# Two attention layers in one kernel: another order of the second layer's lead-in, and one Q projection as rounded products

**Profiler page.** How to read it: one execution, slowest core, us unless ns; L and a number is a source line. 1 busy time by engine, 2 the same in 40 slices (tenths; PEclk the granted TensorE clock), 3 DMA queues, 4 the chain that set the end, 5 groups by cost and what they waited for, 6 DMA issues and landing times.

```text
span 171.0 us, 3633 instructions; the slowest of 8 cores (169.7 to 171.1 us)
## 1 busy us (share of the span) xinstructions
PE 161.6 (94%) x1209; PEld 103.4 (60%) x1212; DVE 115.5 (68%) x241; ACT 106.7 (62%) x207; POOL 54.4 (32%) x92
## 2 busy tenths in 40 slices
PE   7899989989999899999989999999999999999993
PEld 2466658646435587667644454455446757788993
DVE  5935679674785799988688998940152777555940
ACT  3055445866889667564778888888992439554610
POOL 7831303872541213330000013069380670014000
PEclk9999999999999999999999999999999999999999
DMA  5671433497000001448370694800000000000001
GB/s 133 156 196 32 171 73 124 99 184 240 24 4 11 9 0 17 167 97 206 96 160 4 139 237 185 243 6 2 0 4 0 0 0 4 0 2 4 0 4 61
DMA packets 8737, 13.23 MB, mean 77 GB/s; under 512 B 560, under 2 KB 5104, under 8 KB 8720
## 3 DMA queue, kind: packets, MB, share of 16 engines
q1 hardware_dynamic: 8720, 13.00, 29.3%
HBM read 10.15 MB, written 2.62 MB: 75 GB/s over the span
## 4 chain that ended last, share of the span: by engine, by line
PE 75%; DVE 7%; DMA 6%; ACT 6%; issue 3%; SPq 0%; POOL 0%; ACTq 0%; DVEq 0%; POOLq 0%
PE PS L940 14%; PE PS L903 8%; PE PS L814 7%; PE PS L861 6%; PE PS L698 4%; PE PS L891 4%; DMA xT<-in_xT 4%; PE PS L795 3%; PE PS L770 3%; PE PS L802 3%; PE PS L722 3%; PE PS L872 3%; PE PS L845 3%; DMA QK<-mrow 3%; PE PS L832 2%
## 5 line engine op out<-in xcount | busy, mean ns | idle before, releaser
L1185 DVE TENSOR_REDUCE na_half<-PS 128x2 f32<-128x1024 f32 x32 | 38.6, 1223 | 4.5 <-PE PS L861 4.0
L1105 ACT ACTIVATE prob<-PS 128x512 f32<-128x512 f32 x64 | 34.4, 597 | 5.2 <-PE PS L903 4.9
L940 PE MATMUL PS<-prob,Vst 128*32 128x256 f32 (+2 forms) x384 | 31.1, 407 | 0.2 <-ACT prob L1105 0.2
L1103 ACT ACTIVATE prob<-PS 77x512 f32<-77x512 f32 x32 | 17.6, 589 | 4.9 <-PE PS L891 4.2
L814 PE MATMUL PS<-parts,selects 128*128 128x512 f32 (+2 forms) x72 | 17.3, 366 | 1.0 <-DVE parts L1133 0.7
L1005 ACT ACTIVATE parts<-PS,first 128x512 fp32r<-128x512 f32 (+2 forms) x12 | 7.1, 591 | 17.4 <-PE PS L698 9.2
L1366 POOL CAST mp<-na 128x16 fp32r<-128x16 f32 (+1 forms) x12 | 2.7, 226 | 47.3 <-issue 25.0
L903 PEld LDWEIGHTS PS<-Qh,QK 64*128 64x128 f32 x128 | 9.9, 185 | 11.1 <-ACT prob L1105 8.3
L903 PE MATMUL PS<-Qh,QK 64*128 64x256 f32 x128 | 16.0, 326 | 0.5 <-issue 0.5
L861 PE MATMUL PS<-QK,Qh 64*128 64x512 f32 x64 | 14.4, 441 | 0.4 <-DVE na_half L1185 0.2
L940 PEld LDWEIGHTS PS<-prob,Vst 128*32 128x32 f32 (+1 forms) x384 | 8.0, 108 | 9.9 <-issue 5.5
(11 more groups left out here) (137 smaller groups left out, 301.6 us busy)
## 6 DMA issues: line engine op xcount, KB each, us to landing
k_rows<-parts SPq DMA_DIRECT2D x6, 256.0 KB
QK<-k_rows SPq DMA_DIRECT2D x4, 384.0 KB, 5.8
late<-in_late SPq DMA_DIRECT2D x5, 256.0 KB, 5.0
xT<-in_xT SPq DMA_DIRECT2D x2, 512.0 KB, 5.5
X<-in_x SPq DMA_DIRECT2D x2, 512.0 KB, 5.8
xT<-in_w SPq DMA_DIRECT2D x2, 512.0 KB, 7.9
w<-in_w SPq DMA_DIRECT2D x1, 1024.0 KB, 7.1
w_sa<-in_saw SPq DMA_DIRECT2D x1, 768.0 KB, 5.5
```

The source lines that it names most:

```text
L940: ins = mm(out, weight, moving, start=(kt == 0), stop=(k != 1 or kt == KT - 1))
L1103: ins = act_fn(prob0[0:CTX, u % 2, n, :], ps[0:CTX, :], ACT.Exp, scale=SCALE)
L1105: ins = act_fn(prob1[:, u % PROBS1, n:QUAD:2, :], ps.rearrange("p (h t) -> p h t", h=2), ACT.Exp, scale=SCALE)
L1185: return vec.tensor_reduce(na_half[:, g % 2, tb, :, n, tile], ps.rearrange("p (s k) -> p s k", s=2), AX.X, ALU.max, negate=True)
```

**Timings so far.**

- time before, median of 3 runs: 172.97 us (172.85 to 173.05)
- profiled execution, its own time: 172.95 us
- its span on the slowest core: 171.0 us
- granted TensorE clock: 0.999 to 1.0 on all cores
- TensorE busy in the span: 161.6 us (94%)
- VectorE, ScalarE, GpSimd busy: 115.5, 106.7, 54.4 us
- chain that ended last: 75% TensorE, 7% VectorE, 6% transfers, 6% ScalarE

**Reference program.**

```python
# layer 0: cross-attention, x is (2, 1024, 256), ctx is (2, 77, 256)
Q = x @ Wq + bq; K = ctx @ Wk + bk; V = ctx @ Wv + bv
x = merge_heads(softmax(Q K^T / 4) V) + x
# layer 1: decoder block
qkv = layernorm1(x) @ sa_in_w.T + sa_in_b          # q, k, v
x = x + merge_heads(softmax(q k^T / 4) v) @ sa_out_w.T + sa_out_b
x = x + cross_attention(layernorm2(x), ctx) @ co_w.T + co_b
x = x + gelu(layernorm3(x) @ w1.T + b1) @ w2.T + b2
```

**Modification.** In layer 0 a plan entry pair `x0high`/`x0low` splits block 0 of x, and the second projection `("q0", 0, 1)` takes six fp32r products in place of two fp32 ones. In the lead-in of layer 1 `out0` of the last unit and `x1` go ahead of the last products of `q1` and `k1`; `v1` 0 goes ahead of `rq1` 0; `v1` 5 and 6 move ahead by one maximum each; `maxes[4]` moves behind score unit 3, which is then followed by two maxima; `rq1` 3 goes behind score unit 0; `rows1` of the second group of heads goes one unit later. Banks of PSUM for the lead-in follow that (`SPARE1`).

```diff
--- before.py
+++ after.py
@@ -58,7 +58,8 @@
 MAXES1 = QUAD * OT
 RING, SBANKS = 4, 3
 LATE0 = 6
-LEAD1 = 5
+LEAD1 = 4
+DOUBLE1 = 3
 PROBS1 = 4
 WIDE1 = UNITS1 - 13
 PVBANK = RING + SBANKS
@@ -75,7 +76,7 @@
 TAIL.update({("ta2", t, c): RING + 2 * c for t in range(OT) for c in range(KC)})
 TAIL.update({("tp2", n // 4, n // 2 % 2, n % 2): RING + (0, 2, 1)[n % 3] for n in range(8)})
 TAIL.update({("up", f): (RING, RING + 2, 2, 3)[f % 4] for f in range(FC)})
-SPARE1 = (2, 3, RING, RING + 1, RING + 2, PVBANK, RING + 1, PVBANK)
+SPARE1 = (3, 2, RING, RING + 1, PVBANK, RING + 1)
 
 
 C_BQ0, C_BK0, C_SAQ, C_SAK, C_CQ, C_CK, C_G1, C_B1, C_G2, C_B2, C_G3, C_B3, C_SAV, C_CV, C_F1 = range(0, 30, 2)
@@ -110,7 +111,7 @@
         return [("half1", tb, j) for j in js]
 
 
-    plan = [("warm", "start", 8), ("k0", 0), ("warm", "q0", 8), ("q0", 0, 0), ("rk0", 0), ("k0", 1)]
+    plan = [("warm", "start", 8), ("k0", 0), ("warm", "q0", 8)] + [("x0high", c) for c in range(KC)] + [("x0low", c) for c in range(KC)] + [("q0", 0, 0), ("rk0", 0), ("k0", 1)]
     plan += [("rq0", 0), ("rq0", 1), ("q0", 0, 1), ("rq0", 2), ("rq0", 3)] + [("qsplit", c) for c in range(KC)]
     plan += [("xhigh", c) for c in range(KC)] + [("xlow", 0)]
     plan += maxes0(0, range(3)) + [("rk0", 1)] + maxes0(0, range(3, 4)) + [("xlow", 1), ("q0", 1, 0), ("rows0", 0)]
@@ -137,27 +138,29 @@
         plan += {4: [("x1", 3), ("stats", 0, 0, TPB)], 5: [("rstd", 0, 0, TPB), ("ones", 0)]}.get(u, [])
 
     plan += [("x1", last - 1), ("pv0", last), ("q1a", 0), ("k1a", 0, 0)]
-    plan += [("q1", 0), ("out0", last), ("k1", 0, 0), ("x1", last), ("stats", 0, TPB, NT)]
-    plan += [("rq1", 0), ("v1", 0), ("rk1", 0, 0), ("rk1", 0, 1), ("rstd", 0, TPB, NT), ("v1", 1)] + halves(0, (0,))
+    plan += [("out0", last), ("x1", last), ("q1", 0), ("k1", 0, 0), ("stats", 0, TPB, NT)]
+    plan += [("v1", 0), ("rq1", 0), ("rk1", 0, 0), ("rk1", 0, 1), ("rstd", 0, TPB, NT), ("v1", 1)] + halves(0, (0,))
     plan += [("norm", 0, TPB, NT), ("ones", 1), ("k1", 0, 1), ("klow", 0), ("store", "k1", 0, 1)] + halves(0, (1,)) + [("v1", 2)]
     plan += [("t1", 1, 0), ("t1", 1, 1), ("low", 1, 0), ("rq1", 1)] + halves(0, (2,)) + [("low", 1, 1), ("rk1", 0, 2)] + halves(0, (3,))
     blocks = [(g, m) for g in range(1, NQUAD - 1) for tb in range(NB) for m in range(tb, MAXES1, NB)]
     maxes = [("max1", g, m) for g, m in blocks + [(NQUAD - 1, m) for m in range(MAXES1)]]
     plan += [("k1", 1, 0), ("load", "k1", 0, 1), maxes[0], ("k1", 1, 1), ("klow", 1), ("store", "k1", 1, 1)]
-    plan += [("rk1", 1, 0), maxes[1], ("rk1", 1, 1), ("v1", 3)] + halves(1, (0, 1)) + [("v1", 4)] + halves(1, (2,)) + [("v1", 5)]
-    plan += halves(1, (3,)) + [("least1", 0), ("v1", 6), ("rk1", 0, 3), ("q1", 1), maxes[2], ("rows1", 0)]
-    plan += [("rk1", 1, 2), maxes[3], ("rk1", 1, 3), ("rq1", 2), ("rq1", 3), ("load", "k1", 1, 1), maxes[4]]
+    plan += [("rk1", 1, 0), maxes[1], ("rk1", 1, 1), ("v1", 3)] + halves(1, (0, 1)) + [("v1", 4), ("v1", 5)] + halves(1, (2,)) + [("v1", 6)]
+    plan += halves(1, (3,)) + [("least1", 0), ("rk1", 0, 3), ("q1", 1), maxes[2], ("rows1", 0)]
+    plan += [("rk1", 1, 2), maxes[3], ("rk1", 1, 3), ("rq1", 2), ("load", "k1", 1, 1)]
     more = {14: [("bias", 0, 0)], 15: [("bias", 0, 1)], **{5 + n: [("fetch", "late", n)] for n in range(5)},
             11: [("fetch", "w1", 0)], 12: [("fetch", "w1", 1)], 13: [("fetch", "w2")], 20: [("v2",)], 21: [("split1", 0)], 22: [("split1", 1), ("k2", 0)],
             23: [("k2", 1)], 27: [("ta1", 0, 0)], 28: [("mask", 0), ("split2", 0), ("ta1", 0, 1)], 29: [("mask", 1), ("split2", 1)]}
     for t in range(UNITS1 + 1):
         g, kt = divmod(t, KT)
-        plan += [("rows1", g + 1)] if kt == KT - LEAD1 + 2 and g + 1 < NQUAD else []
+        plan += [("rows1", g + 1)] if kt == KT - (2 if g == 0 else 3) and g + 1 < NQUAD else []
         plan += [("v1", KT - 1)] if t == 2 else []
         plan += ([("s1", t, s) for s in range(2)] if t < UNITS1 else [])
         plan += {WIDE1: [("out1", 0)], WIDE1 + 2: [("out1", 1)], (NQUAD - 1) * KT + 3: [("out1", 2)]}.get(t, [])
-        for m in maxes[LEAD1 + t:LEAD1 + t + 1]:
+        next_max = LEAD1 + t + (t > DOUBLE1)
+        for m in maxes[next_max:next_max + (2 if t == DOUBLE1 else 1)]:
             plan += [m] + ([("least1", m[1])] if m[2] == MAXES1 - 1 else [])
+        plan += [("rq1", 3)] if t == 0 else []
         plan += [("pv1", t - 1 if t <= WIDE1 else t - 2)] if t and t != WIDE1 + 1 else []
         plan += more.get(t, [])
     return plan
@@ -356,6 +359,8 @@
         whole_normed = prob1[:, :, :, :].rearrange("p a h t -> p (a h t)").rearrange("p (b k t) -> p b k t", b=2 * NB, k=KC)
         whole_k1 = [whole_normed[:, 0, NB - 1 - tb, :] for tb in range(NB)]
         x_s = [norm_s[0][:, :, n * BLK:(n + 1) * BLK] for n in range(PARTS)]
+        x0_parts = nc.alloc_sbuf_tensor_at("x_first_parts", [P, PARTS, KC, BLK], F32R, offset=prob1_at)
+        x0_s = [x0_parts[:, n] for n in range(PARTS)]
         wq_s = nc.alloc_sbuf_tensor_at("w_q_parts", [P, KC, PARTS, KC, P], F32R, offset=late_at)
         w_sas = (nc.alloc_sbuf_tensor_at("sa_high", [P, KC, 3 * DIM], F32R, offset=late_at),
                  nc.alloc_sbuf_tensor_at("sa_low", [P, KC, 3 * DIM], F32R, offset=prob1_at + NB * KC * BLK * 4))
@@ -397,6 +402,7 @@
         high_ready = sem("high_ready")
         k1_low = sem("k1_low")
         wq_high, wq_split, x_high, x_low = sem("wq_high"), sem("wq_split"), sem("x_high"), [sem(f"x_low{c}") for c in range(KC)]
+        x0_high, x0_low = sem("x0_high"), [sem(f"x0_low{c}") for c in range(KC)]
         sa_high, sa_split = sem("sa_high"), sem("sa_split")
         norm_high, norm_low = [[[sem(f"norm_{x}{n}{c}") for c in range(KC)] for n in range(NB)] for x in ("high", "low")]
         stored = [sem(f"stored{n}") for n in range(CHUNKS)]
@@ -737,11 +743,12 @@
                     return by_token(ps[0:CTX, 0:DIM], ctxT, slice(0, CTX), w_v0 if kind == "v0" else w_cv, slice(0, DIM))
                 if kind == "q0":
                     pe.wait_ge(*((in_second, 16) if i == 0 else (in_third, 16)))
-                    if w[1]:
+                    if w[1] or i:
+                        x, high, low = (x_s, x_high, x_low) if w[1] else (x0_s, x0_high, x0_low)
                         pe.wait_ge(wq_split, i + 1)
                         for k, a, b in [(k, a, 0) for k in range(KC) for a in range(PARTS)] + [(k, 0, 1) for k in range(KC)]:
-                            pe.wait_ge(*((x_low[k], 1) if b else (x_high, k + 1)))
-                            ins = mm(ps, wq_s[:, i, a, k, :], x_s[b][:, k, :], start=(k, a, b) == (0, 0, 0), stop=(k, a, b) == (KC - 1, 0, 1))
+                            pe.wait_ge(*((low[k], 1) if b else (high, k + 1)))
+                            ins = mm(ps, wq_s[:, i, a, k, :], x[b][:, k, :], start=(k, a, b) == (0, 0, 0), stop=(k, a, b) == (KC - 1, 0, 1))
                         return ins
                     pe.wait_ge(in_xT[w[1]], 16)
                     return project(ps, w_q0[i], slice(0, P), xT, slice(w[1] * BLK, (w[1] + 1) * BLK))
@@ -1007,6 +1014,9 @@
                     if w in STORED_WHOLE:
                         act.wait_ge(norm_low[0][NB - 1 - w[1]], 1)
                         act_fn(whole_k1[w[1]], ring(w)[:, 0:count], ACT.Identity, bias=cols[:, c:c + 1]).then_inc(act_read, 1)
+                elif kind == "x0high":
+                    act.wait_ge(in_xT[0], 16)
+                    act_fn(x0_s[0][:, i, :], xT[:, i, 0:BLK], ACT.Copy).then_inc(x0_high, 1)
                 elif kind == "xhigh":
                     act.wait_ge(in_xT[1], 16)
                     act_fn(x_s[0][:, i, :], xT[:, i, BLK:SEQ], ACT.Copy).then_inc(x_high, 1)
@@ -1241,6 +1251,10 @@
                     side(w).then_inc(below2_ready, 1)
                 elif w in READ and READ[w][0] is dve_read:
                     side(w).then_inc(dve_read, 1)
+                elif w[0] == "x0low":
+                    c = w[1]
+                    dve.wait_ge(x0_high, c + 1)
+                    vec.tensor_tensor(x0_s[1][:, c, :], xT[:, c, 0:BLK], x0_s[0][:, c, :].bitcast(FP32), ALU.subtract).then_inc(x0_low[c], 1)
                 elif w == ("xlow", 1):
                     dve.wait_ge(x_high, 2)
                     vec.tensor_tensor(x_s[1][:, 1, :], xT[:, 1, BLK:SEQ], x_s[0][:, 1, :].bitcast(FP32), ALU.subtract).then_inc(x_low[1], 1)
```

**Forecast.** TensorE was taken as the bound, with small waits to fill: 0.26 + 0.3 + 0.2 + 0.5 = 1.26 us, less 0.4 us, leaves about 0.9 us, so 172.1 us, range 171.3 to 172.9 us.

**Outcome.** The kernel needs nearly the same time, 0.26% more.

The changed kernel took 173.56 us (median of 22 executions, 172.77 to 174.22) against 173.01 us for the kernel before (22 executions). The ratio is 1.0026 with a 95% interval of 1.0014 to 1.0037: slower by a quarter of a per cent.

What follows compares the result with a forecast made beforehand.

Steps and rivals of the forecast that it cites:

- the split of block 0's x: Start of layer 0: ScalarE and VectorE were said to have room for this work before 12.8 us.
- The strongest way to the other side: Second group's row transfer lands 1.5 us or more late where TensorE has no idle time, for 173.4 us.
- The rounded projection: Block 0's second projection at the start: 1.88 us in fp32 against 1.62 us in rounded products, so about 0.26 us go.
- The first part of the lead-in: Layer 1's lead-in: last unit's transposes and V projection fill two waits, VectorE's earlier work gives some back; 0.3 us in all.
- the wait of 0.30 us: TensorE's wait in the lead-in, which the transposes of layer 0's last unit were to move into.
- the wait in front of Q's restack: TensorE's wait of 0.33 us in the lead-in, which the V projection was to cover.
- The other moves: V projections fill a maximum's 0.23 us wait, 0.2 us; moved restack and maximum fill first scores' waits, 0.5 of 0.81 us.
- The deduction of 0.4 us for the second group's rows: Taken off the gain: these rows, transposed one unit (about 1.3 us) later, may land after their scores could start.

**Why the prediction was wrong.**

The forecast was 0.9 us faster, 172.1 us, and slower by 0.2% had a chance of 0.08. The kernel became 0.55 us slower by the medians (173.56 against 173.01 us).

**The main cause was in no term of the sum.** The forecast took the split of block 0's x as free, since ScalarE and VectorE had room for it; this step failed. The split adds two VectorE instructions (the low parts of x). In the traces instructions come in fetches of 8 KB on queue 14, and the last fetch moved with the number of VectorE instructions alone: without the two it starts 3.2 us after the issue of the last output transfer, behind the span's end; with them it runs beside that transfer, 0.6 us after its issue, and the last of that transfer's 16 completions lands 2.07 to 2.27 us after the issue instead of 1.73 us. That lengthens a core's span by 0.40 us on average, and 0.14 us comes back behind the span, so 0.26 us of time by these two numbers; measured on its own it cost more. Two idle memsets on VectorE added to the kernel before made it slower by 0.21% (interval 0.09 to 0.34%, 173.28 against 172.88 us, so 0.40 us); eight added to the changed kernel moved the fetch 12 us ahead and brought it to 172.91 against 172.88 us. The strongest way to the other side had been named as a late transfer of the second group's rows, at 173.4 us; the rows of that group landed 1.8 us after their issue on each core, before and after, and the timelines show no wait for them. That 173.4 us is near the measured time is chance.

**The rounded projection, forecast at 0.26 us, was right where it stands and was not kept.** It shrank from 1.88 to 1.56 us, and block 1's projection started 9.00 instead of 9.33 us after the first product of x (medians over 24 cores each, from three profiles with it and three without). By the first values of layer 0, about 0.14 us had been given back, for a reason that was not looked into. By the start of layer 1 no gain can be told: 47.54 us in the mean, with a standard error of 0.11, against 47.62 us with 0.06. Between the two lie waits for the row transfers of layer 0, which took 1.9 to 4.8 us from issue to landing in the kernel before and 1.9 to 5.3 us in the changed one. The slowest profiled core after had two of them in its chain of waits (start and duration in us):

```profile
34.00 4.32 DMA QK<-mrow
...
41.25 5.28 DMA QK<-mrow
```

The slowest core before had only the first, with 4.52 us. This differs from core to core and from run to run; with the projection alone it was no more frequent than without.

**The first part of the lead-in, forecast at 0.3 us, was mis-sized: it brought 0.43 us.** The transposes of layer 0's last unit filled the wait of 0.30 us. The V projection did not cover the wait in front of Q's restack, which stayed at 0.28 us where it had been 0.33 us: with VectorE's normalisation and sum ahead, Q's restack starts 3.94 instead of 3.72 us after layer 1's first product, but now the V projection is done by then. The first maximum came 0.43 us earlier on the median core.

**The other moves, forecast at 0.2 and 0.5 us, left nothing that lasted; this step of the reasoning failed.** It counted idle time of TensorE that would be filled as time won, and took the work that was moved as merely shifted. The moves of the V projections did bring their 0.2 us as far as the transfer of the row maxima: it was issued 0.66 us earlier, 0.23 us more than the first maximum had gained. The waits went too, and the exponentials of unit 1 started 1.34 us earlier. But the moved restack and maxima had to be paid. One maximum goes behind unit 0 and the next three one unit later each (the description of the change has only the one, behind unit 3); up to unit 3 the new order is one maximum behind, with a lead of 1.14 us, and the two maxima behind unit 3 took 1.03 us and brought the lead down to 0.51 us. By unit 7 it was 0.36 us, less than the 0.43 us that the first part had brought. New waits of 0.14 us or more for the row transfer and 0.30 us for ScalarE's copy took their part. The deduction of 0.4 us for the second group's rows stood for a wait that did not come.

**What the moves took away was a cushion.** Before, the last maximum and restack covered the transfer of the row maxima: the first scores started 0.83 to 1.18 us after its landing, and no core waited for it. With them moved, the first scores started 0.14 us after the landing on each of 32 profiled cores, after waits of 0.12 to 0.83 us, so that each late landing is now paid in full. After the longest of these waits TensorE's granted clock fell to half for 3.4 us and the core took 172.5 us. In the 22 executions of the changed kernel 8 had a core with a lowered clock; their mean was 173.70 us against 173.36 us for the other 14, so this adds 0.12 us to the mean. That a wait at the first scores causes it is suggested by one trace and not shown: waits of 0.52 to 0.61 us on five other cores were not followed by a lowered clock, and two cores of the kernel with the projection alone had one without such a wait.

**How far this adds up.** On the mean of the cores it does: the last transfer is issued 0.25 to 0.30 us earlier after layer 1's first product and takes 0.40 to 0.45 us longer, and the mean span rose by 0.13 us (170.48 against 170.35 us). For the time, leave out the executions with a lowered clock. With the fetch moved away the changed kernel then took 172.71 us in the mean against 172.88 us, 0.17 us faster; with the fetch, 173.35 against 173.11 us, 0.24 us slower, which is 0.4 us apart, as with the two memsets. The lowered clock adds 0.12 to 0.14 us. So of the 0.9 us forecast at most about 0.2 us was there, and the lead-in's order alone did not even show that (173.16 against 173.11 us).

**What stays open.** The time is that of the slowest of 8 cores. In executions without a lowered clock it lies 1.0 to 1.1 us above the mean of the cores in the four kernels with the lead-in's new order, and 0.8 us above it in the kernels without. The lost cushion gives a part: from layer 1's first product to the last transfer's issue the cores differ by 0.5 us with the new order (a core with a lowered clock left out) and by 0.2 us without. The rest was not settled.

The Trainium skill, "Runtime: NRT & Kernel Launch", section "Instruction fetch mechanics", says that a sequencer streams its program ahead through its own queue, in blocks of 16 KiB, at a cost that is mostly hidden. The traces agree for a fetch that lies 12 us ahead of the last transfer, which cost nothing that can be seen; here q8 fetched 16 KB and q14 8 KB, so the block's size differs by queue, and one fetch was not hidden, because it met the transfer that everything waits for.

The Trainium skill, "DMA: Bandwidth & Descriptors", section "Queues, rings and completion order", says that refills of instructions run on row 14, and that a DMA engine switches between its rows packet by packet. The rows for q14 and the single late completion out of 16 agree with it: 15 pieces of the transfer came by 1.83 us in both kernels, the last one 0.3 to 0.5 us late. That the late piece shared a DMA engine with the fetch is not shown.

**What to carry to other kernels.**

When a small change to a kernel of this length moves the time by 0.2 to 0.4 us, look at the last transfer and at the instruction packets first: compare the packets per queue inside the span and the last transfer's time to landing, then add a few idle instructions to the engine whose program changed. A few no-ops separate what the change does from where it puts a fetch. Don't count a wait as gain until the work that fills it has been followed to where it was taken from, and see what transfer that work had been covering.

**What the runs showed that was not expected.**

- Two VectorE instructions which do nothing, placed 47 us ahead of the end, made the kernel 0.21% slower (0.09 to 0.34%) through an 8 KB instruction fetch beside the last output transfer: 1.73 us to landing without it, 2.07 to 2.35 us with it in that kernel, and up to 2.40 us in the others.
- The same fetch just after the end of the span costs too: the time minus the slowest span was 1.96 us with it there, 1.82 us with it inside the span, and 1.81 us with it 12 us before the end.
- The first scores of layer 1 start 0.14 us after the row transfer's landing on all 32 profiled cores with the new order; the landing varies from 1.8 to 2.4 us after the issue, and without the new order a distance of 0.8 us or more hid this.
- On one core a wait of 0.83 us of TensorE, with TensorE otherwise nearly always busy, was followed by a granted clock of 0.50 from 86.56 to 90.00 us and by about 2 us more in that core's span.
